# Graph kernel, layer one: GpSimd gathers at most five groups ahead of TensorE, in place of thirteen groups that shrink to four

## The edit

`lag_of` returns 5 for every group of layer one. Before, it returned 13 for the first 80 of layer one's 105 groups, and from there half of the number of groups left, down to 4. The ring keeps its 13 places. Layer two's lead is the same number as before (the smaller of 15 and the larger of 5 and `(45 - g) // 2`). No other wait and no instruction's work is changed, the ranks included.

```diff
-GROUPS_L = (sum(GROUPS[:LAST]), GROUPS[LAST])
-LEAST_LAG = 4
+LEAD = 5
+LEAST_LAG = 5
...
         def lag_of(s, g):
 
-            l, gg = int(s == LAST), (GROUPS_BEFORE[s] if s < LAST else 0) + g
-            left = GROUPS_L[0] - gg if l == 0 else 2 * RING_L[1] - (gg - RING_L[1])
-            return min(RING_L[l], max(LEAST_LAG + l, left // 2))
+            if s < LAST:
+                return LEAD
+            return min(RING_L[1], max(LEAST_LAG, (3 * RING_L[1] - g) // 2))
```

## The computation

```python
h = jnp.maximum(_layernorm(x, axis=-1), 0.0)
neigh = segment_sum(h[src], dst, 3125)                 # layer one
rst = (1.0 + eps[0]) * h + neigh
x = x + relu(relu(rst @ W1 + b1) @ W2 + b2)

h = jnp.maximum(_layernorm(x, axis=-1), 0.0)
weights = einsum('rb,bio->rio', coefficients, bases)   # 16 relations
# layer two: as the kernel stacks them, row = src and col = dst of the edge
out = h @ w_self.T
out = out.at[row].add(h[col] @ weights[edge_type])     # per edge
x = x + out
```

## Baseline

| | before |
|---|---|
| median of 3 executions | 1478.44 us (1477.71 to 1487.31) |
| profiled execution | 1490.06 us, span 1488.2 us |
| PE busy | 928.1 us, 62% |
| DVE busy | 704.8 us, 47% |
| ACT busy | 372.8 us, 25% |
| POOL busy | 827.9 us, 56% |
| gathers of layer one (L421) | 416, 436.4 us busy, 1049 ns each |
| matmuls on gathered rows, layer one (L1001) | 1248, 247.6 us busy, 345 ns each |

### Its profile

The page is one execution under the profiler, slowest core; times in us unless marked ns, Lnnn a source line. Parts: engine busy times, 40 slices in busy tenths (PEclk is TensorE's granted clock), DMA queues, the critical chain, the costliest instruction groups (busy, mean ns, idle before and its releaser), DMA issues.

```text
span 1488.2 us, 13150 instructions
## 1 busy us (share of the span) xinstructions
PE 928.1 (62%) x3799; PEld 553.1 (37%) x3799; DVE 704.8 (47%) x2165; ACT 372.8 (25%) x945; POOL 827.9 (56%) x833
## 2 busy tenths in 40 slices
PE   5624960579690598999967844937566354555455
PEld 2411440234240165666743312525345232333233
DVE  8812780647477596898945401314333221232222
ACT  8211520335340075777823302200000000000000
POOL 0375437577617467655760472066666666666663
PEclk8665975779695888999988956967677665676567
DMA  3522322234322134333422734711111111111114
GB/s 82 156 78 62 87 65 79 68 97 122 83 64 79 51 86 116 94 103 86 120 56 69 241 106 133 249 50 45 45 44 48 46 46 46 46 48 46 44 47 69
DMA packets 50307, 122.86 MB, mean 83 GB/s; under 512 B 16156, under 2 KB 27021, under 8 KB 47487
## 3 DMA queue, kind: packets, MB, share of 16 engines
q0 software_dynamic: 33088, 67.82, 18.3%
q1 hardware_dynamic: 16844, 52.62, 11.4%
q10 hardware_dynamic: 308, 1.60, 0.4%
HBM read 71.86 MB, written 50.10 MB: 82 GB/s over the span
## 4 chain that ended last, share of the span: by engine, by line
PE 30%; another core or an unknown queue 12%; issue 10%; POOL 9%; DVE 8%; DMA 1%; ACT 0%; POOLq 0%; DVEq 0%; ACTq 0%
PE ps L997 10%; POOL gathered L421 9%; PE ps L970 5%; PE ps L972 5%; PE ps L1079 4%; PE ps L1001 4%; DVE spare L680 2%; DVE node_hot L804 1%; DVE spare L630 1%; DMA gathered<-z_table,row_of 1%; PE ps L1056 0%; DVE spare L888 0%; PE ps L1046 0%; DVE scratch L741 0%
## 5 line engine op out<-in xcount | busy, mean ns | idle before, releaser
L421 POOL DMA_INDIRECT gathered<-h_table,row_of x416 | 436.4, 1049 | 342.3 <-issue 117.0
L421 POOL DMA_INDIRECT gathered<-z_table,row_of x410 | 389.0, 949 | 296.9 <-issue 118.0
L997 PE MATMUL ps<-node_hot,gathered 128*128 128x250 f32 x820 | 278.0, 492 | 234.2 <-issue 122.7
L804 DVE TENSOR_SCALAR node_hot<-iota_f,key_of 128x250 f32<-128x250 f32 x410 | 140.4, 375 | 374.3 <-remote 168.5
L997 PEld LDWEIGHTS ps<-node_hot,gathered 128*128 128x128 f32 x820 | 186.2, 244 | 325.7 <-issue 304.1
L1001 PE MATMUL ps<-node_hot,gathered 128*128 128x506 bf16 (+1 forms) x1248 | 247.6, 345 | 86.1 <-issue 62.3
L496 ACT ACTIVATE place_val_b<-place_hot,code_b 125x128 f16<-125x128 f16 x400 | 173.3, 519 | 159.3 <-DVE place_hot L731 137.7
L1001 PEld LDWEIGHTS ps<-node_hot,gathered 128*128 128x128 bf16 x1248 | 124.6, 101 | 192.9 <-issue 124.0
L488 ACT ACTIVATE scratch<-scratch,code_b 125x208 f16<-125x208 f16 (+1 forms) x328 | 115.0, 431 | 270.0 <-DVE scratch L756 217.1
L970 PE MATMUL ps<-scratch,place_val_a 125*128 125x410 f16 x400 | 145.0, 362 | 10.4 <-DVE scratch L741 7.3
L972 PE MATMUL ps<-scratch,place_val_b 125*128 125x410 f16 x400 | 142.7, 357 | 1.0 <-issue 1.0
(11 more groups left out here) (170 smaller groups left out, 542.2 us busy)
## 6 DMA issues: line engine op xcount, KB each, us to landing
z_table<-spare SPq DMA_DIRECT2D x50, 448.0 KB
z_table<-zeros_z SPq DMA_DIRECT2D x19, 896.0 KB
gathered<-h_table,row_of POOLq DMA_INDIRECT x416
gathered<-z_table,row_of POOLq DMA_INDIRECT x410
z_table<-spare SPq DMA_DIRECT2D x50, 52.0 KB
z_table<-zeros_z SPq DMA_DIRECT2D x19, 104.0 KB
out<-x_sb SPq DMA_DIRECT2D x6, 224.0 KB
h_table<-gathered SPq DMA_DIRECT2D x1, 1092.0 KB
```

The source lines that it names most:

```text
L421: pool.indirect_dma_start(place if s == LAST else place.rearrange("p j d -> p (j d)"), None, z_table if s == LAST else h_table, bass.Indir ...
L804: V.tensor_scalar(node_hot_of[s][:, k % HOTS[s], :], (iota_f if s == LAST else iota_h)[:, 0:WIDE[s]], key_of[s][:, k:k + 1], None, ALU.is_ ...
L997: last = T.matmul(psf[:, bass.ds(offs[i], WIDE[s])], rows, node_hot_of[s][:, k % HOTS[s], :], start=False, stop=False, skip_group_check=True)
```

## Forecast, written ahead of the run

Layer one was taken as bound, where slowest, by a TensorE stall that goes with GpSimd's long unbroken gather streaks. 37 + 27 + 8 + 9 - 15 = 66 us gained gave 1412 us, 1378 to 1448 in 8 cases of 10.

## On the chip

The edit saved 1.4% of the run time.

The kernel with the change takes 1455.67 us (median of 10 executions, 1448.52 to 1468.48) against 1478.80 us (10 executions, 1470.99 to 1493.22): a ratio of 0.9855, with a 95% interval of 0.9813 to 0.9898. It is faster by 1.5%, 23 us, where 66 us were forecast, and the time lies 8 us above the stated range.

A forecast was written before the change was run, and what follows sets the result against it.

The forecast's parts named there:

- the first two gains: Layer one, first sort and second ranks: shorter gather streaks save 27 us and 37 us.
- the third ranks: Third streak of layer one, where the ranks' own VectorE work fills most of the time: minus 8 us.
- what is given back: Beside layer two's sort: without the shrinking lead, more of 140 us look like the slower ones, plus 15 us.
- the last groups: End of layer one: the last groups, five ahead in place of four, wait less, minus 9 us.
- The path to the other side: Sorting stretches: five groups drained at once, GpSimd never pauses, crawl spreads, 1503 us; slower by over 1% had 0.05.
- TensorE's supply of instructions: Layer one's long gather streaks: gathers were taken to hold up this supply; a streak 40 us shorter.

## Review

### Why the prediction was right in its direction and too high in its size

**The main cause of the outcome.** When GpSimd issues layer one's gathers one every 1.25 us without a break, then after some 20 of them (14 to 26 in the streaks looked at) TensorE, VectorE and ScalarE all but stop, until the streak ends: from 231 to 268 us before, none of them ran an instruction while GpSimd issued 30. The old lead of thirteen groups let 60, 52 and 52 gathers run at the start of the three parts; five groups let 20 run in each. The second ranks fell from 69.7 to 29.2 us, the third from 75.8 to 54.5, the first sort from 137.8 to 112.1. Two runs show that the streak is the cause. With the old lead and the sixth group only held back until the ranks were done, the ranks took 29.0 and 54.0 us. With the old lead and each gather followed by a clear of 0.33 us, so one every 1.56 us, the second ranks took 23.8 us, the stretch from 231 to 268 us held 156 matmuls in place of none, and the kernel took 1459.45 us in place of 1478.97.

**Right: the place and nearly the size of the first two gains.** The first sort was to gain 27 us and the second ranks 37, and they measured 25.7 and 40.5. The first agreement is partly luck. The forecast had 57 gathers at 1.38 us from 84 us on, which ends at 163, yet wrote 170, and counted 27 us from 200, where the difference is 30. The gathers took nearly what was forecast: the 57 went from 85.4 to 167.4 us, 82 us. But the sort ended at 180.2, 13 us after them, and before at 203.3.

**Too small: the third ranks, 8 us forecast, 21.3 measured.** The assumption was that VectorE's own work fills them. It fills the first 31 us, which are the same in both kernels, and not the rest, where VectorE and TensorE answer each other step by step. The chain of waits of the kernel before there (start, us, what):

```profile
471.34 0.58 PE ps L937 x2
...
487.76 2.50 another core or an unknown queue
490.28 2.07 DVE spare L680
492.38 1.38 DVE spare L680
```

and after, where TensorE does the 40 matmuls of the same step in one go:

```profile
422.34 0.57 PE ps L937 x2
...
429.16 0.55 DVE spare L680
429.84 15.53 PE ps L950 x40
```

From the first of these to the step that starts at 490.3, 19.0 us passed, and after 6.8. The step itself, 25.5 us from 490.3 to 515.8, took 16.3 from 429.2 to 445.5. The streak, which ended at 507.1 before, was over at 417.3.

**The step that failed: what is given back.** The prediction took off 15 us, for layer two's sort alone. There 31.3 were lost, and 14.6 more beside the second sort, for which the sum had no term: 45.9 us in the two profiled executions. The forecast looked at what the shrinking lead did in the last 140 us of its sort and put the loss of it at 15 us without a working (by its own rows, 137 against 87 matmuls in 20 us, all 140 us at the slower pace would cost some 80, an estimate); and it took the stock of thirteen groups for worthless. With thirteen throughout and no shrink, layer two's sort took 275.4 us against 256.9: 18.5 us for the missing rest that the shrinking lead gave GpSimd (9.0 against the 266.4 us of the kernel with five in the first two parts and the shrink in the third). With five it took 288.2, and 292.4 where five stood in part 2 alone, so 13 to 17 more, which may be the small lead.

How the rest is lost shows in the breaks of over 0.6 us between GpSimd's gathers beside that sort. Before, from 523 to 735 us, 128 gathers came in 18 streaks, 7 each. After, from 453 to 735, 188 came in 19, 10 each, and with thirteen throughout, from 510 to 744, 156 in 16, again 10 each. Nor does a lead of five bound a streak where TensorE uses the rows as fast as they come. With the change GpSimd issued 32 gathers in a row in the first sort and 40, 40 and 31 in the second, and the crawl came back near the end of them: from 117 to 129 us TensorE ran 19 matmuls and VectorE nothing. The second sort took 154.6 to 170.6 us in the four runs with the old lead there and no other change to its gathers but their bytes, and 181.6 and 182.4 in the two with five. The reading, which no run tests alone, is that groups in stock let TensorE go on while GpSimd falls behind: from 231 to 268 us after, GpSimd issued 26 gathers, 5.7 us for a group of four, and TensorE ran 136 matmuls, which at twelve a group and eight a sort batch is a group in 5.4 us. The waits after, from 204 to 440 us, show rows that come late, and crawls still:

```profile
PEld ps L1001 <- issue: 73.9, 72, 9.1
...
PE ps L1001 <- DMA gathered<-h_table,row_of: 22.6, 13, 2.8
```

In that stretch of the kernel before nothing waited for gathered rows, and the first of these waits came to 38.5 us. The 12.8 us between thirteen and five are no more than the scatter of such a stretch (167.0 and 154.6 us for the second sort in two kernels that are the same there), so the price of the small lead is not shown, and of the two the missing rest is the better shown: thirteen throughout took 1491.69 us against 1480.61, ratio 1.0082 (1.0040 to 1.0125).

**The sum.** In the pair of profiled runs: 66 forecast, plus 13.3 (third ranks), plus 3.5 (second), minus 1.3 (first), minus 16.3 and 14.6 (given back), minus 3.7 (the last groups gained 5.3, not 9), minus 5.7 in stretches without a term, gives 41.2 us. The medians say 23; the other 18 us are the distance of the two profiled runs from their medians (11.3 and 6.9).

**The path to the other side** (a stock drained at once, the crawl spread over all sorting, 1503 us) did not come, but crawls beside the sorting did (117 to 129 us), in the stretches where 46 us were given back; how much of the 46 they make was not measured. Where the start alone was held and the lead then grew back to thirteen, the kernel took 1502.88 us. That this is the same number is chance: there the crawl came from the fill-up, which is itself a long streak, and not from a drained stock.

**What the change leaves.** With five in the first two parts, and thirteen that shrink in the last, the kernel took 1441.10 us against 1480.61, ratio 0.9717. The change is a gain in parts 0 and 1 and none in part 2: with five there alone, ranks and last groups gained 25 us and the sort lost 36. Layer two, which the change leaves alone, was not tried. Before, GpSimd gathers there in streaks of up to 55, and TensorE is idle on issue for 122.7 us ahead of the matmuls on gathered rows.

**What was claimed of the mechanism.** The prediction took the gathers to hold up TensorE's supply of instructions. That is not shown. From 225 to 275 us before, with all engines but GpSimd stopped from 231 on, the DMA view has one queue at work, the gathers' own:

```profile
DMA packets 1775, 3.64 MB, mean 73 GB/s; under 512 B 592, under 2 KB 1184, under 8 KB 1775
...
q0 software_dynamic: 1775, 3.64, 27.5%
```

There is no instruction packet in it, though VectorE went on at 272.96, so the standstill did not end with the arrival of one. The Trainium skill ("Runtime: NRT & Kernel Launch", Instruction fetch mechanics) says that a sequencer fetches its next page of instructions over a DMA queue of its own while it works on the present one. The missing packet agrees with a fetch that was already done. With a third of the bytes the second ranks took 70.9 us, so it is not the volume either. Why the other engines stop while GpSimd issues stays open.

### What to carry to other kernels

A queue of gathers that runs ahead is not free: look for long stretches in which GpSimd issues without a wait and the other engines idle on "issue" or "remote", and see if they go on when GpSimd pauses. Cut the streak, by a short lead where the other engines are serial, or by spacing the gathers; where GpSimd is slower than its consumer a stock may be worth keeping, which is not shown here. A limit that helps at a part's start can cost beside a busy stretch, so choose it per stretch. Take the size from medians: the ten executions before spread over 1.5% and the ten after over 1.4%.

### What the runs showed of the hardware

In the crawl of the first part TensorE, VectorE and ScalarE tick in step, most of the idle times being put down to issue. The timeline before, from 85 to 91 us:

```profile
85.88 0.35 DVE L804 TENSOR_SCALAR node_hot<-iota_h,key_of 128x506 bf16<-128x506 f16 x1 [0.91 <-issue]
...
85.90 0.40 ACT L488 ACTIVATE scratch<-scratch,code_b 125x131 f16<-125x131 f16 x1 [1.02 <-DVE scratch L756]
87.28 0.35 DVE L804 TENSOR_SCALAR node_hot<-iota_h,key_of 128x506 bf16<-128x506 f16 x1 [1.04 <-issue]
87.29 0.58 PE L1001 MATMUL ps<-node_hot,gathered 128*128 128x506 bf16 x1 [3.15 <-issue]
87.30 0.41 ACT L488 ACTIVATE scratch<-scratch,code_b 125x131 f16<-125x131 f16 x1 [1.00 <-issue]
...
88.68 0.40 DVE L804 TENSOR_SCALAR node_hot<-iota_h,key_of 128x506 bf16<-128x506 f16 x1 [1.04 <-issue]
88.70 0.40 ACT L488 ACTIVATE scratch<-scratch,code_b 125x131 f16<-125x131 f16 x1 [0.99 <-issue]
...
89.39 0.58 PE L1001 MATMUL ps<-node_hot,gathered 128*128 128x506 bf16 x1 [1.52 <-issue]
```

VectorE and ScalarE start one instruction each 1.40 us, within 0.02 us of each other, and TensorE's starts fall on the same grid of 0.7 us (87.29, 89.39). GpSimd's gathers keep their 1.25 us. The crawl begins after 14 to 20 gathers in three streaks, which began at 56.7, at 203.9 and, with the start held, at 232.0 us, where the engines slowed at 81, at 226 and near 250. With the change it was later in the streak that began at 85.4 us: it came at 117, after 26. It outlasts the last gather by 3 to 5 us. TensorE's granted clock falls to 0.50 (1.2 GHz) from 92 to 132 us, after it has all but stopped, and rises towards 1.00 (2.4 GHz) once work goes on: 0.90 over the 63 us that follow 137 us.
